# Readout of a quadratic attention with the shifted queries read back from DRAM features-first

## The edit

Queries are normalised tile by tile, transposed once (features on partitions, four heads by 32 features, row d * 4 + h) and stored in a DRAM tensor `turned` of 192 rows for each half of the heads. Readout then goes by units: 28 chunks of 224 nodes, two halves of four heads each, 56 units. For a unit, four DMAs read four shifts each, with all 32 features and four heads (128 partitions, 4 x 224 elements), three small ones the rest. Six matmuls with 0/1 matrices spread the plain queries over the partitions in PSUM, VectorE multiplies the shifted queries in place, and the moments (128 x 32) stand while 224 nodes move, with head h on output partitions 32h to 32h+31. The first of two `part`s is the denominator, repeated over the 32 partitions of its head by moments copied 32 times. The last term, `mom1`, becomes a constant added by VectorE. The loop over tiles becomes an unrolled run of 245 slots, one for each group of edges; seven early slots prepare seven tiles of queries, then a unit takes four slots. The ring of gathered groups has four buffers instead of five.

```diff
@@ moments
-            for a in (pairsT, restT, oneT, keep.mom, keep.momw):
+            for a in (pairsT, restT, oneT):
                 nc.gpsimd.memset(a[:], 0.0).then_inc(zeroed, 1)
...
-            for h2 in range(2):
-                src = slice(64 * h2, 64 * h2 + DV)
-                dst = slice(DV * h2, DV * h2 + DV)
-                for hp in range(HP):
-                    for t in range(TPH):
-                        nc.vector.tensor_scalar(keep.mom[:, (2 * hp + h2) * TPH + t, dst],
-                                                acc[:, hp, t * P:(t + 1) * P][:, src],
-                                                keep.factor[:, min(t, 1):min(t, 1) + 1], None, ALU.mult)
+            for f, t in ((0, slice(0, 1)), (1, slice(1, TPH))):
+                for h2 in range(2):
+                    c, shape = 64 * h2, [P, HP, t.stop - t.start, D]
+                    nc.vector.tensor_scalar(mom[:, :, h2, t, 0, :], tiles[:, :, t, c:c + 1].broadcast_to(shape),
+                                            keep.factor[:, f:f + 1], None, ALU.mult)
+                    nc.vector.tensor_scalar(mom[:, :, h2, t, 1, :], tiles[:, :, t, c + 1:c + DV],
+                                            keep.factor[:, f:f + 1], None, ALU.mult)
...
@@ readout
-RING = 3
+RING = 4
+TOK = 224
+SUB = TOK // 2
+CHUNKS_Q = NPAD // TOK
+UNITS = 2 * CHUNKS_Q
+UPB = UNITS // BATCHES
+EARLY = LB
+SLOTS_Q = (QUERIES - EARLY) // BATCHES
+QUAD = HEADS // 2
+LOADS = TPH + 3
...
+    def pool_fetch(self, pool, n):
+        after(pool, self.summed, n - RING + 1)
+        for t in range(GE):
+            col = (self.first + n) * GE + t
+            self.nc.gpsimd.indirect_dma_start(
+                self.rows[:, n % RING, t, :], None, self.table,
+                bass.IndirectOffsetOnAxis(ap=self.keep.idxT[:, col:col + 1], axis=0)).then_inc(self.gathered[n % RING], 16)
...
+    def tensor_sum(self, pe, n):
+        pe.wait_ge(self.hot_ready, n + 1)
+        pe.wait_ge(self.gathered[n % RING], (n // RING + 1) * (16 * GE))
+        after(pe, self.added, n - 1)
...
+            def load(u):
+                c, half, k = u // 2, u % 2, u % 2
+                m = ((c + 1) * TOK + P - 1) // P - 1
+                for t in (m - 1, m):
+                    sp.wait_ge(q_stored[t % 2], 64 * (t // 2 + 1))
+                after(sp, multiplied, u - 1)
+                cols = slice(c * TOK, (c + 1) * TOK)
+                for j in range(TPH):
+                    a = qs[half, 4 * j * QUAD:(4 * j + 1) * QUAD, cols]
+                    shifted = bass.AP(a.tensor, a.offset, [(QUAD * NPAD, 4), (QUAD * NPAD, D), (NPAD, QUAD), (1, TOK)])
+                    sp.dma_start(sh[:, k, j], shifted).then_inc(loaded[k], 16)
+                sp.dma_start(qh[:, k, :], qs[half, 0:P, cols]).then_inc(loaded[k], 16)
...
+            def features(u):
+                v.wait_ge(plain_ready, u + 1)
+                v.wait_ge(loaded[u % 2], 16 * LOADS * (u // 2 + 1))
+                for j in range(TPH):
+                    a = sh[:, u % 2, j].rearrange("p (a b) n -> p a b n", b=2)
+                    nc.vector.tensor_tensor(a, a, plain[:, :, 0:2 * TOK].rearrange("p a (b n) -> p a b n", b=2),
+                                            ALU.mult).then_inc(feats_ready, 1)
...
+            def spread(u):
+                pe.wait_ge(loaded[u % 2], 16 * LOADS * (u // 2 + 1))
+                after(pe, feats_ready, (TPH + 1) * u)
+                for h in range(QUAD):
+                    nc.tensor.matmul(plain[:, h // 2, h % 2 * TOK:(h % 2 + 1) * TOK],
+                                     four[:, h].rearrange("p s d -> p (s d)"), qh[:, u % 2, :],
+                                     start=True, stop=True)
+                for a in range(2):
+                    last = nc.tensor.matmul(plain2[:, a * TOK:(a + 1) * TOK],
+                                            two[:, 2 * a:2 * a + 2].rearrange("p h s d -> p (h s d)"), qh[:, u % 2, :],
+                                            start=True, stop=True)
+                last.then_inc(plain_ready, 1)
+
+            def multiply(u):
+                half = u % 2
+                after(pe, o_ready, u)
+                for j in range(TPH):
+                    pe.wait_ge(feats_ready, (TPH + 1) * u + j + 1)
+                    for part in range(2):
+                        for h in range(QUAD):
+                            nc.tensor.matmul(y[h * D:(h + 1) * D, part * TOK:(part + 1) * TOK],
+                                             keep.mom[:, QUAD * half + h, j, part, :], sh[:, u % 2, j, h, :],
+                                             start=(j == 0 and part == 0), stop=False, skip_group_check=True)
+                pe.wait_ge(feats_ready, (TPH + 1) * (u + 1))
+                for part in range(2):
+                    for a in range(2):
+                        last = nc.tensor.matmul(y[64 * a:64 * (a + 1), part * TOK:(part + 1) * TOK],
+                                                keep.momw[:, 2 * half + a, part].rearrange("p h d -> p (h d)"), rest[:, a, :],
+                                                start=False, stop=True, skip_group_check=True)
+                last.then_inc(multiplied, 1)
...
+            def body(b, k, n):
+                g.tensor_sum(pe, n)
+                t = next_tile(b, k, 0)
+                if t is not None:
+                    project(t)
+                t = next_tile(b, k, 3)
+                if t is not None:
+                    turn_q(t)
+                if k % 4 == 1 and k < 4 * UPB:
+                    spread(UPB * b + k // 4)
+                if k % 4 == 3 and k < 4 * UPB:
+                    multiply(UPB * b + k // 4)
+                if k % 8 == 1 and k >= 9:
+                    project_output(4 * b + (k - 9) // 8)
+            slots(early, body)
```

More of the change, by code:

```diff
@@ L554, in __init__ @@
         self.bank = s.ps(name, [P, 512])
+        self.per = per
         self.z = self.bank[:, 0:HEADS * DW].rearrange("p (h d) -> p h d", d=DW)
@@ L771, in _ @@
             last.then_inc(turned, 1)
-FB = 4
-FCH = FT // FB
-RING = 3
-assert FT % FB == 0 and TPH == FB
-def readout(nc, keep, table, x, x1):
+            pe.wait_ge(one_ready, 1)
+            for x in range(2):
+                for half in range(2):
+                    last = nc.tensor.matmul(proj[:, 2 * x + half:2 * x + half + 1],
+                                            mom1[:, x, 4 * half:4 * half + 4, :].rearrange("o h d -> o (h d)"),
+                                            keep.ones[0:1, 0:1], start=True, stop=True)
@@ new lines, in _, with __init__, norms, vector_hot @@
+            last.then_inc(turned, 1)
+RING = 4
+FIRST_Q, QUERIES = GPT_KEYS * TILES, GPT_QUERIES * TILES
+BATCHES = TILES // LB
+TOK = 224
[7 more added lines that the diff above has]
+LOADS = TPH + 3
+assert CHUNKS_Q * TOK == NPAD and UPB * BATCHES == UNITS and EARLY + SLOTS_Q * BATCHES == QUERIES
+class Stream:
+    def __init__(self, nc, s, keep, table, first, per, beside, banks):
+        self.nc, self.keep, self.table, self.first, self.per = nc, keep, table, first, per
+        self.beside, self.banks = beside, banks
+        self.rows = s.sb("s_rows", [P, RING, GE, C])
+        self.hot = s.sb("s_hot", [P, RING, GE, WIN])
+        self.node_regs = [nc.vector.alloc_register(f"s_node{j}") for j in range(per)]
+        self.gathered = s.sems("gathered", RING)
+        self.equal_ready, self.hot_ready, self.norms_ready, self.summed, self.added = (s.sem(n) for n in (
+            "equal_ready", "hot_ready", "norms_ready", "summed", "added"))
+    def norms(self, n):
+        at = HEADS * DW + WIN + n // self.per % 2 * (self.per * GE)
+        return self.beside.bank[:, at:at + self.per * GE]
+    def pool_fetch(self, pool, n):
[5 more added lines that the diff above has]
+                bass.IndirectOffsetOnAxis(ap=self.keep.idxT[:, col:col + 1], axis=0)).then_inc(self.gathered[n % RING], 16)
+    def vector_hot(self, v, n):
+        at, j = (self.first + n) * GE, n % self.per
+        shape = [P, GE, WIN]
+        if j == 0:
+            after(v, self.hot_ready, n - self.per)
+            self.nc.vector.tensor_copy(self.norms(n), self.keep.nrmT[:, at:at + self.per * GE])\
+                .then_inc(self.norms_ready, 1)
+        after(v, self.summed, n - RING + 1)
+        self.nc.vector.tensor_tensor(self.hot[:, n % RING],
+                                     self.beside.offsets.rearrange("p (o w) -> p o w", o=1).broadcast_to(shape),
+                                     self.keep.winT[:, at:at + GE].rearrange("p (c o) -> p c o", o=1).broadcast_to(shape),
+                                     ALU.is_equal).then_inc(self.equal_ready, 1)
+        v.wait_ge(self.norms_ready, n // self.per + 2)
+        v.wait_ge(self.equal_ready, n + 1)
+        self.nc.vector.tensor_tensor(self.hot[:, n % RING], self.hot[:, n % RING],
+                                     self.norms(n)[:, j * GE:(j + 1) * GE].rearrange("p (c o) -> p c o", o=1)
```

(237 more changed lines are left out.)

162 lines of the change are left out of this document (55 added, 107 removed).

## The program it belongs to

```python
# gnn: 200,000 edges sorted by dst, 20 relations
h_all = einsum('ni,rio->nro', xn, weight)
agg = segment_sum(h_all[src, rel] * norm, dst, N)
# mix: 8 heads of D = 32, scale = D ** 0.25
qn = normalize(q) * (scale * temperature)
kn = normalize(k) * scale
v1 = concat([1, v])
kv_mod = einsum('bhni,bhnj,bhne->bhije', kn, kn, v1 / N)          # the moments
kv = einsum('bhnd,bhne->bhde', kn, v1 / N)
y = einsum('bhni,bhnj,bhije->bhne', qn, qn, kv_mod) \
    + scale ** 2 * einsum('bhnd,bhde->bhne', qn, kv) + scale ** 4 * sum(v1 / N)
y = y[..., 1:] / y[..., :1]
x = x + relu(agg) + y @ Wproj.T + bproj
```

## Baseline

| | before |
|---|---|
| time, median of 3 | 3679.12 us (3678.89 to 3682.35) |
| the profiled execution: its time, its span | 3674.79 us, 3673.1 us |
| granted TensorE clock over the span | 0.927 of full |
| first and last readout matmul into `q_y` | 1564.1 us, 2802.4 us |
| between 1900 and 2300 us: PE, DVE, ACT, POOL busy | 393.38, 224.40, 97.89, 302.81 us |
| the same stretch: granted clock, DMA share, bytes moved | 0.96, 0.40, 115 GB/s |
| DVE product of one head pair, `q_qq`, 128x1024 | 1216 ns |
| DVE sum into `k_aggT`, 128x128 | 285 ns |

### Its profile

One profiled execution on the slowest core, in us unless ns is written; L12 is line 12 of the kernel. 1 busy time (PEld: TensorE's weight loads), 2 busy tenths in 40 slices (PEclk: granted clock), 3 DMA queues, 4 the chain that ended last, 5 costly groups with the idle time before them and its releaser, 6 DMA issues. The chain is left out here.

```text
span 3673.1 us, 63600 instructions
## 1 busy us (share of the span) xinstructions
PE 3282.1 (89%) x21285; PEld 2747.8 (75%) x21286; DVE 1813.1 (49%) x4139; ACT 793.5 (22%) x1877; POOL 1711.2 (47%) x1887
## 2 busy tenths in 40 slices
PE   4999999958888888799999999999995999259998
PEld 3888888835555555499999999999995666159997
DVE  5444444457777777645555555555552333111111
ACT  2222222201000100012222222222221333013332
POOL 0000000047777777567777777777773000333322
PEclk8999999979999999779999999999997999679999
DMA  3444444433333333233334343334345211011111
GB/s 128 209 185 205 202 189 208 189 114 105 104 104 104 104 104 104 75 98 116 113 117 116 113 116 116 113 116 116 113 117 176 93 61 50 1 34 53 53 54 37
DMA packets 140549, 415.42 MB, mean 113 GB/s; under 512 B 41794, under 2 KB 66874, under 8 KB 134098
## 3 DMA queue, kind: packets, MB, share of 16 engines
q0 software_dynamic: 88752, 243.07, 22.6%
q1 hardware_dynamic: 51746, 171.74, 11.8%
HBM read 260.04 MB, written 155.57 MB: 113 GB/s over the span
## 5 line engine op out<-in xcount | busy, mean ns | idle before, releaser
L499 POOL DMA_INDIRECT g_queries_rows<-table,k_idxT x980 | 930.9, 950 | 337.8 <-issue 290.0
L499 POOL DMA_INDIRECT g_keys_rows<-table,k_idxT x588 | 561.1, 954 | 252.7 <-issue 175.2
L437 PE MATMUL r_acc<-r_w_high,r_xT 128*128 128x512 f32 x1960 | 538.6, 393 | 11.4 <-DVE r_xT L390 11.4
L535 PE MATMUL g_queries_sum<-g_queries_hot,g_queries_rows 128*128 128x64 f32 x3920 | 486.8, 279 | 21.4 <-DMA g_queries_rows<-table,k_idxT 16.4
L535 PEld LDWEIGHTS g_queries_sum<-g_queries_hot,g_queries_rows 128*128 128x128 f32 x3920 | 471.3, 197 | 27.1 <-issue 20.3
L852 ACT COPY q_fT<-q_turned 128x512 f32<-128x512 f32 x441 | 254.9, 586 | 830.8 <-PE q_turned L962 830.8
L437 PEld LDWEIGHTS r_acc<-r_w_high,r_xT 128*128 128x128 f32 x1960 | 365.9, 189 | 85.6 <-issue 11.7
L974 PE MATMUL q_y<-k_mom,q_fT 128*128 128x66 f32 x3136 | 425.0, 281 | 0.0
L974 PEld LDWEIGHTS q_y<-k_mom,q_fT 128*128 128x128 f32 x3136 | 399.0, 200 | 17.3 <-issue 17.3
L535 PEld LDWEIGHTS m_turn<-g_keys_hot,g_keys_rows 128*128 128x128 f32 x2352 | 285.8, 199 | 120.2 <-issue 57.4
L535 PE MATMUL m_turn<-g_keys_hot,g_keys_rows 128*128 128x64 f32 x2352 | 305.4, 285 | 69.0 <-DMA g_keys_rows<-table,k_idxT 61.8
(11 more groups left out here) (249 smaller groups left out, 3868.9 us busy)
## 6 DMA issues: line engine op xcount, KB each, us to landing
table<-k_aggT SPq DMA_DIRECT2D x49, 2560.0 KB, 7.5
g_queries_rows<-table,k_idxT POOLq DMA_INDIRECT x980
rows<-n_both SPq DMA_DIRECT2D x7, 1792.0 KB, 6.4
g_keys_rows<-table,k_idxT POOLq DMA_INDIRECT x588
k_wd<-in_L_ffn_Wd_dram POOLq DMA_DIRECT2D x8, 1024.0 KB, 18.6
x<-q_res SPq DMA_DIRECT2D x49, 128.0 KB
n_both<-x SPq DMA_DIRECT2D x7, 896.0 KB, 5.3
r_x<-in_x_dram POOLq DMA_DIRECT2D x48, 128.0 KB, 2.3
```

Source lines behind the costliest of these rows:

```text
L437: last = nc.tensor.matmul(acc[:, c % BANKS, :], xT[:, k, a, kc, :], w[:, kc, c * RPC:(c + 1) * RPC, :].rearrange("p r o -> p (r o)"), star ...
L499: self.nc.gpsimd.indirect_dma_start(self.rows[:, j, t, :], None, self.table, bass.IndirectOffsetOnAxis(ap=self.keep.idxT[:, col:col + 1], ...
L535: last = self.nc.tensor.matmul(self.sums[j][:, k * WIN:(k + 1) * WIN], self.rows[:, j, t, k * P:(k + 1) * P], self.hot[:, j, t, :], start= ...
```

## Measured

Change in run time: +20.2%.

The changed kernel takes 4423.81 us (median of 4, 4412.65 to 4431.52) against 3680.73 us for the kernel before: a ratio of 1.2015, 95% interval 1.1987 to 1.2044. It is 743 us slower.

A forecast was written before the change was run, and what follows sets the result against it. The prediction took GpSimd's 980 gathers (1,221 us) to bound readout, with TensorE below at 1,090 us. It summed 3679 - 19 (waits) - 4 (tail) + 9 (waits that remain) = 3665 us, range 3648 to 3728.

The forecast's parts named there:

- the one on DMA: In readout, DMA reads 103 MB more, about 83 GB/s beside 115, so its share goes from 0.40 to roughly 0.75.
- The way to slower: In readout, reads crowd gathers or TensorE drops to half clock; GpSimd waits 60 us in all: 3725 us; slower 0.28.
- GpSimd as the floor of readout: In readout, 980 gathers at 1.25 us each, 1,221 us, stay unchanged and bound the stage of about 1,245 us.
- The gain of 14 us: Whole kernel: 3679 - 19 - 4 + 9 = 3665 us, from GpSimd's waits and tail, less waits that remain.
- 4 us of tail: At readout's end, some 4 us go, since the last unit is done before the last group.
- TensorE's part: In readout, TensorE's work shrinks to 1,090 us at full clock, 88% of GpSimd's floor, where before it was all.
- a twofold overlap: In readout's moments matmuls, blocks on four partition groups overlap twofold, as measured on two; 72 instructions take 7.2 us a unit.
- The forecast's 1,090 us: TensorE in readout: 540 us for 56 units, 448 for group sums, some 100 for projections, turning and output.
- VectorE's part: In readout, VectorE has four products of 896 elements a unit, no more than before.
- The clock: In readout, TensorE's slack partly goes into low clock: eight instructions took 1.8 us instead of 1.0 behind a wait.

## Looking back

### Why the prediction was wrong

The forecast was 3665 us, the measured time 4423.81 us.

**The main cause.** The four large loads of a unit run on 4 of the 16 DMA engines, because the outermost dimension of their source is the 4 shifts. A unit is 224 nodes and half of the heads; in it GpSimd issues four groups of four gathers. A unit's loads take about 27 us to hand over where GpSimd needs 20 us for its gathers; TensorE waits 873 us for them, in program order ahead of the sums of the groups, and GpSimd waits 764.8 us for free buffers instead of 19.4. With the source's two outer dimensions swapped, and the same rows, bytes and number of loads, the kernel took 3654.39 us; with two loads of two shifts each in place of one of four, 5507.16 us. The waits of TensorE for the loads were 6.6 us on 16 engines, 873 on 4 and 1,946 on 2, while a row of 896 bytes took its engine 47, 48 and 45 ns in the mean.

**The step that failed** was the one on DMA: "103 MB more, about 83 GB/s beside 115, so the share goes from 0.40 to roughly 0.75", taken as harmless. The time that a unit's loads take stood in no term of the sum; it was 27 us against the 20 us of GpSimd. A mean share over 16 engines is a bound only for work that is spread over 16. The share came out at 0.47, lower than forecast, and that was the sign of trouble: most of the engines were idle most of the time while everything waited for four. (An estimate: the large loads' rows are 24.5 us of the 35 in which a unit came round, 0.70 of the four engines, and the gathers took another 0.23.) With the loads on 16 engines the share was 0.75, as forecast. The traffic was 223 GB/s, where the forecast adds up to 115 + 83 = 198: its 103 MB are the four large loads alone, and the kernel moved 127 MB more (542.03 against 415.42), with the small loads and the stores of the queries. The way to slower was named (reads and gathers that crowd each other, or the clock), but priced at 60 us, and what happened was another mechanism: neither GpSimd's gathers (953 ns each) nor the rows became slower.

**GpSimd as the floor of readout** was right as a floor, but the changed kernel lay far above it. A gather took 953 ns and 0.3 us of issue in the changed kernel as before. With the loads on 16 engines, 980 gathers set the pace again, with 10.8 us of waits for TensorE in place of 19.4.

**The gain of 14 us** was to come from GpSimd's waits for TensorE, 19 us less 9 that remain, and 4 us of tail. With the loads on 16 engines it was 25 us: 3654.39 against 3679.41 us. The two traces differ by 21 us. The last group sum of readout began 10 us earlier (2799.0 to 2789.2 us; the waits went from 19.4 to 10.8), as forecast. From it to the last store of readout it took 2.9 us instead of 8.4, so the tail gave 5.5 us, near the 4 forecast. The rest, some 6 us, had no term: it lies at the start of the gate, where VectorE's first use of the gate's loads came 25.8 us behind that store instead of 32.5. Why is not shown.

**TensorE's part** shrank, and by more than forecast. A unit has 12 instructions that spread the plain queries and 72 with the moments. I had assumed a twofold overlap for blocks of 32 columns on four partition groups, and 7.2 us for the 72 matmuls with the moments in a unit. The timeline of TensorE in the kernel with the features outermost (start, duration, instructions):

```profile
2115.76 1.73 PE L1131 MATMUL q_plain<-q_qh,q_four 128*128 128x224 f32 x8
2117.33 0.92 PE L1135 MATMUL q_plain<-q_qh,q_two 128*128 128x224 f32 x4
...
2129.91 4.03 PE L1147 MATMUL q_y<-q_sh,k_mom 128*32 128x224 f32 x64
2133.87 0.98 PE L1153 MATMUL q_y<-q_rest,k_momw 128*64 128x224 f32 x8
2134.78 3.79 PE L858 MATMUL q_sums<-s_hot,s_rows 128*128 128x64 f32 x32
```

The 12 spread instructions took 2.5 us (2.4 forecast), so 0.2 us each on the full array; the 72 with the moments took 4.87 us, of which 64 took 3.96 us, 0.06 us each. That is 3.2 times as fast as on the full array. Even this need not be TensorE's own limit, since the four products of VectorE that these matmuls wait for, 1.08 us each, come at about the same rate. The Trainium skill, "TensorEngine Tiling (Array Packing)", section "Theoretical Speedup", gives up to 4x for a dimension of at most 32; the 3.2 times of this trace lie within it. In the stretch from 1900 to 2300 us TensorE was busy 347 of 400 us, against 393 before, at a granted clock of 0.87. (The forecast's 1,090 us are 89% of its floor of 1,221, not 88.)

**VectorE's part**, which the forecast held to be no more than before, grew from 224 to 262 us of 400; a reciprocal of 1.55 us a unit is the largest new piece. It stayed under GpSimd's pace and cost nothing that shows.

**The clock** fell, as the forecast had it (there from eight instructions that took 1.8 us behind a wait; 1.06 us elsewhere in that trace), but it was a consequence. Behind a wait for the loads the spread matmuls took twice as long: from 2433 to 2438 us the granted clock was 0.50, the lower of the clock's two levels (1.2 GHz). The timeline of TensorE in the changed kernel:

```profile
2433.62 3.36 PE L1129 MATMUL q_plain<-q_qh,q_four 128*128 128x224 f32 x8 [21.86 <-DMA q_wrap<-turned]
```

That is 3.36 us for what took 1.73 above. Over a stretch of 400 us of readout the granted clock was 0.75. In the kernel with the loads on 16 engines the granted clock in readout was still 0.87, against 0.96 before, since TensorE has slack and idles, and this did not slow it: GpSimd waited only 10.8 us for TensorE.

**The order in SyncE's program**, which I did not look at, cost something beside the slow loads: with the store issued behind the next load the kernel took 4252.92 us, 171 us less. With the loads on 16 engines the same reordering brought nothing (3661.59 against 3654.39 us).

### What to carry to other kernels

Count not only the bytes of a DMA but the engines that carry it: look at the outermost dimension of the access pattern, above all where shifts or taps of an overlapping window are laid out first, and put a dimension that 16 divides outside: here 32 features in place of 4 shifts. A transfer that waits while the mean DMA share is low, an issuing queue that is held for microseconds per DMA where similar ones take 0.6 us, and fewer than 16 packets of 4 bytes a DMA are the signs of it. The time of a round can then be estimated beforehand: rows times ns a row (47 here), divided by the engines that carry them. A new stream on another engine's path must be held against the pace of the slowest engine in time for one round, not as a share of the whole.

### What the runs showed of the hardware

- One order of two dimensions made a factor of seven in how long a DMA of 512 rows of 896 bytes holds its issuing queue: 4.70 us in the median on 4 engines, 0.65 us on 16. On 2 engines a DMA of half as many rows held it 5.19 us.
- The rows themselves cost their engine the same, 47.8, 46.7 and 45.5 ns in the mean with loads on 4, 16 and 2 engines. So a long hold of the issuing queue went with few engines, and not with slow rows.
- A small DMA issued behind such loads is held with them: `q_qh`, 128 rows, held the queue 7.7 us in the median in the changed kernel, and 1.2 us with the large loads on 16 engines.
- VectorE's reciprocal is dear by the element: 1,553 ns for 128x224, where adding a constant to the same columns took 444 ns and a reciprocal of 128x8 took about 200 ns. It was hidden behind GpSimd's pace in the kernel with the loads on 16 engines, where VectorE was busy 262 of 400 us.
